# Row operands of a graph network's Strassen products: state halves transposed by the DMA engines instead of by TensorE

## The edit

The four sums are formed on the transposed state (feature layout) by VectorE, from `state_t` into `xsum`, which takes the place of a diagonal matrix that is no longer needed. ScalarE and VectorE split the new state and the sums into fp16 halves in that same layout, in a buffer `turn` of 28 blocks of 128 x 128: 8 blocks (256 KB) for portion 0, 20 blocks (640 KB) for portion 1. SyncE issues one transposing DMA for each portion, `turn` to `xop`, 32 in all. TensorE's transposes, the bank they used and ScalarE's copy out of it are removed. `turn` is one buffer: a chunk's `rows_hi` waits until both transposes of the chunk before it have landed. For the last chunk of a step, portion 0 is now split ahead of the sixth gate tile's activation. `load_group(1, 1)` is issued after step 0's transposes.

```diff
-        xop = ....rearrange("p (x s m f) -> p x s m f", x=NX, s=2, m=PAIRS)
+        xop = ....rearrange("p (c b f) -> p c b f", c=CH, f=P)
-        stg = pq_words[:, 0:slot_words].rearrange("p (b n) -> p b n", b=8)
+        turn = pq_words[:, 0:NX * 2 * P].bitcast(F16)
+        xsum = diag_words[:, :].rearrange("p (i m n) -> p i m n", i=4, m=2)
+        turn_blocks = (slice(0, 8), slice(8, 28))
@@ sync
+            def turn_rows(n):
+                for f in range(2):
+                    sp.wait_ge(s_xl, 2 * n + f + 1)
+                    if f == 0:
+                        need(sp, s_p4, 4 * (n // CH))
...
+                    bs = turn_blocks[f]
+                    sp.dma_start(xop[:, n % CH, bs, :], turn[:, bs.start * P:bs.stop * P], transpose=True) \
+                        .then_inc(s_turn[f], 16)
             load_group(1, 0)
+            for c in range(CH):
+                turn_rows(c)
...
             load_group(1, 1)
             for t in range(1, STEPS):
                 for g in range(4):
...
                         load_group(t + (g + 2) // 4, (g + 2) % 4)
+                if t < LAST:
+                    for c in range(CH):
+                        turn_rows(CH * t + c)
@@ scalar
-            def bring_rows(n, f):
-                act.wait_ge(s_tr, 2 * n + f + 1)
-                nc.scalar.copy(blocks, tr_bank[:, :]...).then_inc(s_nat, 1)
             def rows_hi(n, f):
                 if f == 0:
+                    act.wait_ge(s_new, FT * n + 1)
+                    for part in range(2):
+                        need(act, s_turn[part], 16 * n)
+                    nc.scalar.activation(turn[:, 0:4 * P], new[:, 0, :], ACT.Identity, scale=SIGX).then_inc(s_xh, 1)
                 else:
+                    act.wait_ge(s_new, FT * n + 2)
+                    nc.scalar.activation(turn[:, 8 * P:10 * P]..., new[:, 1, :]..., ACT.Identity, scale=SIGX)
                     act.wait_ge(s_xs, n + 1)
-                nc.scalar.activation(xop[:, xs, 0, 2 * c:2 * c + 2, :], stg[:, bs, :], ACT.Identity, scale=SIGX)
+                    nc.scalar.activation(turn[:, 12 * P:20 * P]..., xsum, ACT.Identity, scale=SIGX).then_inc(s_xh, 1)
@@ scalar, gates
+                    if t < LAST and c == CH - 1 and gi == 4:
+                        rows_hi(n, 0)
@@ vector, row_sums: the same four operations
-                b11, b12, b21, b22, s1, s2, s3, s4 = [stg[:, i, :] for i in range(8)]
+                b = [state_t[:, f, cols(n % CH)].rearrange("p (m e n) -> p e m n", m=2, e=2) for f in range(FT)]
+                s1, s2, s3, s4 = [xsum[:, i] for i in range(4)]
@@ tensor
             def first_group(t):
-                transposes(n, 0)
-                pe.wait_ge(s_xl, 2 * n)
+                pe.wait_ge(s_turn[0], 16 * n)
                 product(bank_a, g, X11, M11, early, final=False)
+                pe.wait_ge(s_turn[1], 16 * n)
                 product(bank_b, g, XS2, MT2, early, final=False)
-                transposes(n, 1)
                 product(bank_e, g, XS1, MT1, early, final=False)
-                pe.wait_ge(s_xl, 2 * n + 1)
+                pe.wait_ge(s_turn[0], 16 * (n + 1))
                 product(bank_a, g, X11, M11, late, first=False).then_inc(s_p1, 1)
                 product(bank_c, g, XS4, M22, early, final=False)
                 product(bank_a, g, X12, M21, every, first=False).then_inc(s_p2, 1)
-                pe.wait_ge(s_xl, 2 * n + 2)
+                pe.wait_ge(s_turn[1], 16 * (n + 1))
                 product(bank_b, g, XS2, MT2, late, first=False).then_inc(s_p6, 1)
-            def transposes(n, f): ...
```

More of the change, by code:

```diff
@@ L86, in gnn_program @@
         xop_words = sb("xop_words", [P, NX * PAIRS * P], F32)
-        xop = xop_words[:, :].bitcast(F16).rearrange("p (x s m f) -> p x s m f", x=NX, s=2, m=PAIRS)
+        xop = xop_words[:, :].bitcast(F16).rearrange("p (c b f) -> p c b f", c=CH, f=P)
         state_n = xop_words[:, 0:JT * D].bitcast(F16).rearrange("p (j s f) -> p j s f", j=JT, s=2)
@@ L124, in gnn_program @@
         ident = sb("ident", [P, P], F16)
-        ident32 = sb("ident32", [P, P], F32)
         ones = sb("ones", [P, P], F16)
@@ L140, in gnn_program @@
         gate_bank = bank[4:7]
-        tr_bank = bank[7]
         kept = nc.dram_tensor("kept_operands", (2 * 2, P, PAIRS, NX * CW // 4), F32, kind="Internal").ap()
@@ L151, in gnn_program @@
         s_cast = sem("s_cast")
-        s_const0, s_const, s_id32 = sem("s_const0"), sem("s_const"), sem("s_id32")
+        s_const0, s_const = sem("s_const0"), sem("s_const")
         s_mx, s_mall = sem("s_mx"), sem("s_mall")
@@ L176, in gnn_program @@
         s_sph, s_spl = sem("s_sph"), sem("s_spl")
-        s_tr, s_nat = sem("s_tr"), sem("s_nat")
+        s_turn = [sem("s_turn0"), sem("s_turn1")]
         s_xs, s_xc, s_xh, s_xl = sem("s_xs"), sem("s_xc"), sem("s_xh"), sem("s_xl")
@@ L194, in pq_slot, with operand_block @@
             return c if t == 0 else 2 + c % 2
+        def operand_block(xo, part, mm):
+            if xo in (X11, X12):
+                return 4 * part + 2 * mm + (1 if xo == X12 else 0)
+            if xo == X22:
+                return 8 + 2 * part + mm
+            return 12 + 8 * part + 2 * (xo - XS1) + mm
+        turn_blocks = (slice(0, 8), slice(8, 28))
         def p0_bank(c, f):
@@ L285, in load_group @@
                     sp.dma_start(slot_w[d][:, ms, :], kept[g][:, ms, :]).then_inc(s_slot[d], 16)
+            def turn_rows(n):
[3 more added lines that the diff above has]
+                        need(sp, s_p4, 4 * (n // CH))
+                        if n == 0:
+                            sp.wait_ge(s_p0, 2 * CH)
+                            for i in range(3):
+                                sp.wait_ge(s_kept_a[i], 16 * len(range(i, RING_A, 3)))
+                    bs = turn_blocks[f]
+                    sp.dma_start(xop[:, n % CH, bs, :], turn[:, bs.start * P:bs.stop * P], transpose=True) \
+                        .then_inc(s_turn[f], 16)
             store_raw(0)
@@ L309, in _ @@
                         load_group(t + (g + 2) // 4, (g + 2) % 4)
+                if t < LAST:
+                    for c in range(CH):
+                        turn_rows(CH * t + c)
+            sp.wait_ge(s_xl, 2 * CH * LAST)
             sp.dma_start(b2_all, o2_b.partition_broadcast(P)).then_inc(s_b2, 16)
@@ L329, in _ @@
                                     pattern=[[-1, P]], channel_multiplier=1).then_inc(s_const, 1)
-            pool.wait_ge(s_const, 2)
-            nc.gpsimd.tensor_copy(ident32[:, :], ident[:, :]).then_inc(s_id32, 1)
             pool.wait_ge(s_mx, 1)
@@ L404, in split_hi @@
                     .then_inc(s_sph, 1)
-            def bring_rows(n, f):
-                act.wait_ge(s_tr, 2 * n + f + 1)
[L408 to L411, removed]
             def rows_hi(n, f):
                 c = n % CH
+                new = state_t[:, :, cols(c)]
                 if f == 0:
[L416 to L420, removed]
-                else:
+                    act.wait_ge(s_new, FT * n + 1)
+                    for part in range(2):
+                        need(act, s_turn[part], 16 * n)
+                    nc.scalar.activation(turn[:, 0:4 * P], new[:, 0, :], ACT.Identity, scale=SIGX).then_inc(s_xh, 1)
+                else:
+                    act.wait_ge(s_new, FT * n + 2)
+                    nc.scalar.activation(turn[:, 8 * P:10 * P].rearrange("p (m n) -> p m n", m=2),
+                                         new[:, 1, :].rearrange("p (m e n) -> p e m n", m=2, e=2)[:, 1],
+                                         ACT.Identity, scale=SIGX)
                     act.wait_ge(s_xs, n + 1)
-                xs, bs = (slice(0, 2), slice(0, 2)) if f == 0 else (slice(2, NX), slice(3, 8))
-                nc.scalar.activation(xop[:, xs, 0, 2 * c:2 * c + 2, :], stg[:, bs, :], ACT.Identity, scale=SIGX) \
-                    .then_inc(s_xh, 1)
+                    nc.scalar.activation(turn[:, 12 * P:20 * P].rearrange("p (i m n) -> p i m n", i=4, m=2),
+                                         xsum, ACT.Identity, scale=SIGX).then_inc(s_xh, 1)
             def gate_act(n, gi):
@@ L461, in gates @@
                         rows_hi(CH * t + moves[gi - 1][0], 1)
[L462 to L466, removed]
+                    if gi in moves and moves[gi][1] == 0:
+                        rows_hi(CH * t + moves[gi][0], 0)
+                    if t < LAST and c == CH - 1 and gi == 4:
+                        rows_hi(n, 0)
                     if t == 0 and gi == 3 and c + 1 < CH:
@@ L556, in _ @@
                 n = CH * t - 1
-                bring_rows(n, 0)
-                rows_hi(n, 0)
-                bring_rows(n, 1)
                 rows_hi(n, 1)
@@ L756, in rows_lo @@
                 c = n % CH
-                xs, bs = (slice(0, 2), slice(0, 2)) if f == 0 else (slice(2, NX), slice(3, 8))
+                new = state_t[:, :, cols(c)]
                 dve.wait_ge(s_xh, 2 * n + f + 1)
```

(27 more changed lines are left out.)

## The program it belongs to

```python
Af, AfT = A.astype(f32), A.astype(f32).T          # 2048 x 2048, about 0.8% ones
state = x                                         # 2048 x 256
for _ in range(5):
    s_in, s_out = state @ in_W.T + in_b, state @ out_W.T + out_b
    a_in, a_out = Af @ s_in, AfT @ s_out
    a = concat([a_in, a_out, state])              # 2048 x 768
    r, z = sigmoid(a @ r_W.T + r_b), sigmoid(a @ z_W.T + z_b)
    h = tanh(concat([a_in, a_out, r * state]) @ h_W.T + h_b)
    state = (1 - z) * state + z * h
out = layernorm(x + tanh(state @ o1_W.T + o1_b) @ o2_W.T + o2_b)
```

## Where the time went without the edit

| | |
|---|---|
| time, median of 3 runs | 1045.94 us |
| the profiled execution, its own time | 1046.88 us |
| its span in the trace | 1044.9 us |
| TensorE busy | 1019.8 us (98%) |
| VectorE busy | 592.2 us (57%) |
| ScalarE busy | 415.6 us (40%) |
| GpSimd busy | 37.7 us (4%) |
| mean share of granted TensorE clock | 0.991 |
| TensorE's share of the chain that ended last | 94% |
| DMA traffic | 119.63 MB, 114 GB/s on average |

### Its profile

One profiled execution on the slowest core, in us unless ns is written; L12 is line 12 of the kernel. 1 busy time (PEld: TensorE's weight loads), 2 busy tenths in 40 slices (PEclk: granted clock), 3 DMA queues, 4 the chain that ended last, 5 costly groups with the idle time before them and its releaser, 6 DMA issues.

```text
span 1044.9 us, 11717 instructions
## 1 busy us (share of the span) xinstructions
PE 1019.8 (98%) x4776; PEld 473.5 (45%) x4776; DVE 592.2 (57%) x920; ACT 415.6 (40%) x555; POOL 37.7 (4%) x44
## 2 busy tenths in 40 slices
PE   7999999999999999999999999999999999999994
PEld 3444444444444444444444444444444444444442
DVE  4999867894344347544433664354347434446756
ACT  3656665552143136413411662142146314322442
POOL 0311000000000000000000000000000002001100
PEclk8999999999999999999999999999999999999997
DMA  9998980104430330033003301410330035001101
GB/s 337 394 413 340 393 304 21 41 21 161 150 132 1 131 152 1 1 141 141 1 0 141 141 1 40 174 69 1 141 141 1 1 141 186 1 1 41 41 1 40
DMA packets 28869, 119.63 MB, mean 114 GB/s; under 512 B 2064, under 2 KB 17040, under 8 KB 20624
## 3 DMA queue, kind: packets, MB, share of 16 engines
q1 hardware_dynamic: 25968, 109.98, 27.5%
q0 software_dynamic: 2304, 8.39, 2.0%
q10 hardware_dynamic: 544, 0.52, 0.1%
HBM read 102.11 MB, written 16.78 MB: 114 GB/s over the span
## 4 chain that ended last, share of the span: by engine, by line
PE 94%; DVE 2%; ACT 1%; DMA 1%; issue 1%; SPq 1%; ACTq 0%; DVEq 0%
PE bank L1191 44%; PE bank L1103 36%; PE bank L1046 11%; PE bank L1204 1%; DMA tmp<-in_adj 1%; PE bank L1235 1%; PE bank L1216 1%; SPq L245 0%; DVE areg L903 0%; DVE pq_words L942 0%; DVE ln_st L895 0%; ACT pq_words L511 0%; ACT areg L579 0%; ACT areg L377 0%; PE bank L1086 0%
## 5 line engine op out<-in xcount | busy, mean ns | idle before, releaser
L1103 PE MATMUL bank<-areg,xop_words 128*128 128x512 fp8e4 x1792 | 390.5, 379 | 1.1 <-DVE pq_words L942 1.1
L1191 PE MATMUL bank<-pq_words,w 128*128 128x512 f16 x1440 | 327.8, 379 | 0.0
L1103 PEld LDWEIGHTS bank<-areg,xop_words 128*128 128x128 f16 x1792 | 174.7, 98 | 212.1 <-DVE pq_words L942 3.1
L1191 PEld LDWEIGHTS bank<-pq_words,w 128*128 128x128 f16 x1440 | 140.9, 98 | 168.6 <-DVE pq_words L968 0.2
L432 ACT ACTIVATE tmp<-bank,bias_sb,scal 128x512 f32<-128x512 f32 x120 | 93.2, 777 | 204.6 <-PE bank L1191 204.3
L511 ACT ACTIVATE pq_words<-pq_words 128x512 f16<-128x512 f32 x48 | 30.2, 630 | 236.8 <-DVE pq_words L954 140.6
L777 DVE SCALAR_TENSOR_TENSOR bank<-deg_words,vdeg,bank 128x512 f32<-128x512 f16 x120 | 90.0, 753 | 55.8 <-ACT bank L446 54.6
L1191 PE MATMUL bank<-split,w 128*128 128x512 f16 x480 | 116.7, 379 | 1.9 <-issue 1.9
L1046 PE MATMUL bank<-areg,xop_words 128*128 128x512 fp8e4 x512 | 113.7, 385 | 3.4 <-ACT areg L377 3.4
L446 ACT ACTIVATE bank<-deg_words,vdeg 128x512 f32<-128x512 f16 x120 | 82.7, 691 | 5.2 <-DVE deg_words L752 1.5
L1046 PEld LDWEIGHTS bank<-areg,xop_words 128*128 128x128 f16 x512 | 50.7, 99 | 65.9 <-issue 7.4
(11 more groups left out here) (119 smaller groups left out, 618.1 us busy)
## 6 DMA issues: line engine op xcount, KB each, us to landing
areg<-kept_operands SPq DMA_DIRECT2D x32, 1792.0 KB, 10.7
tmp<-in_adj SPq DMA_DIRECT2D x16, 1024.0 KB, 7.0
tmp<-in_adj_t SPq DMA_DIRECT2D x16, 1024.0 KB, 8.2
kept_operands<-xop_words POOLq DMA_DIRECT2D x11, 512.0 KB, 8.1
areg<-in_x SPq DMA_DIRECT2D x8, 512.0 KB, 7.9
kept_operands<-areg SPq DMA_DIRECT2D x4, 1024.0 KB, 9.5
kept_operands<-tmp POOLq DMA_DIRECT2D x5, 512.0 KB, 3.2
pq_words<-in_gate_w SPq DMA_DIRECT2D x6, 384.0 KB, 5.8
```

What stands on the lines that cost most here:

```text
L1103: last = nc.tensor.matmul(dst[:, :], xop[:, xo, part, m, :], slot8[g % 2][:, m, mo, :], start=first and m == pairs[0] and part == 0, stop= ...
L1191: last = nc.tensor.matmul(dst[:, :], w16[:, k, wp, feat(gi)], rhs, start=False, stop=i == KT - 1 and (wp, xp) == PASSES[-1], skip_group_ch ...
```

## A guess before measuring

TensorE, 98% busy, was taken to bound the kernel where the change acts: 1045.9 - 14.1 (displaced by transposes) - 0.9 (transposes' waits for the new state) + 1 (small waits) = 1031.9, say 1032 us; range 1029 to 1061 us.

## Timing with the edit

The edit hardly moved the run time (-0.43%).

The changed kernel takes 1041.8 us, the median of ten runs (1038.88 to 1044.41), where the kernel before takes 1045.74 us in ten runs beside it (1043.77 to 1050.23). The ratio is 0.9957, 95% interval 0.9944 to 0.9971: 0.43% faster, about 4.5 us (the two medians lie 3.9 us apart), where about 14 us (1.3%) had been forecast. The direction was right and the size was not. That 1041.8 us lies inside the range of 1029 to 1061 us is no merit of the account: the range reached so far up for slow transfers, which did not come.

The account below looks back on a forecast made before the run.

Parts of the forecast that it names:

- slow transfers: Transposing DMAs running well below the plain rate, 640 KB taking 14 us; the case behind the upper end, slower given 0.30.
- What the removed transposes are worth: On TensorE at the seam between steps: 32 groups of four transposes displace 0.44 us each, 14.1 us.
- The tight place it watched: First group of a step: late operands wanted 7.8 and 14.7 us after its start, leaving each transpose about 8 us.
- no wait: In the first group, TensorE would not wait for the late operands' transposing DMAs, 640 KB taking 4 to 6 us.
- How fast the transposes are: Transposing DMAs as fast as plain loads at 167 KB per us; 640 KB in 4 to 6 us with start-up.
- The way to the other side: 640 KB takes 14 us, four first groups wait 6 us each, gates as much; some 30 us, 1062 us; slower 0.30.
- Its third part: In the gates: ScalarE, held by the single buffer, holds them back as much again as the first groups' 6 us waits.
- The step that failed: In the gates: ScalarE may wait a few us for the single buffer, within three gate banks' slack; 1 us allowed.
- 1 us of small waits: Allowance of 1 us added to the forecast time, given after ScalarE's possible single-buffer waits in the gates.

## Afterwards

### Why the prediction missed the size

**The main cause.** About 14 us of gain were forecast and about 4.5 us came. The new kernel holds ScalarE in front of a chunk's first split until both transposes of the chunk before have landed, and once a step that wait outlasts the slack of the gates' pipeline. In steps 1 to 3 ScalarE sat 6.5, 6.5 and 7.6 us before the split of chunk 1. TensorE then idled 2.0, 2.0 and 3.1 us for the seed of a gate bank, and ran below full clock behind two of the three, which cost 3.1 us more. Together this made the three steps 10.8 us longer than they had to be. With the wait cut to what the data need (each portion for its own transpose) and every DMA kept, the kernel took 1032.4 us, ratio 0.986 (0.984 to 0.988), and each step 190.5 us, where the changed kernel's steps took 192.7, 194.4 and 195.2 us and those of the kernel before 194.0 us. This is shown, and it is shown a second way: with the wait kept but the 640 KB transpose issued about 2 us sooner, ScalarE waited 4.3 us at that place, TensorE was not held in these steps, and the kernel took 1032.0 us.

**What the removed transposes are worth: right.** The prediction took 0.44 us for a group of four from the starts of the matmuls, 14.1 us in all, and not the 19.3 us that the row gave as busy. With each transpose done twice in the kernel before, a step grew by 3.49 us for eight groups, 0.436 us each, or 14.0 us for 32. In the timed runs that kernel took 12.1 us more (10.3 to 13.9).

**The tight place it watched, the late operands of the first group: right in the outcome, not in the room it gave.** The prediction had the last chunk's two splits done at about the group's start and 6.5 us after it, which left 256 KB and 640 KB about 8 us each until TensorE wants them, 7.8 and 14.7 us after the start. TensorE waited once for such a transpose, 0.3 us. But the single buffer held ScalarE here too, so the splits came late. At the seam from step 1 to 2 (start us, us, engine, line [idle before]; the group, ScalarE's first split, the end of the second split on VectorE):

```profile
426.04 16.57 PE L1134 MATMUL bank<-areg,xop_words 128*128 128x512 fp8e4 x76
...
428.13 0.72 ACT L441 ACTIVATE pq_words<-state_t,scal 128x512 f16<-128x512 f32 x1 [4.27 <-DMA xop_words<-pq_words]
...
434.17 1.28 DVE L787 SCALAR_TENSOR_TENSOR pq_words<-diag_words,scal,pq_words 128x1024 f16<-128x1024 f32 x1
```

With VectorE's part the first split ended at 429.6, so the two ended 3.6 and 9.4 us after the group's start. That left 4.2 and 5.3 us for transposes that landed in 3.0 and 4.8 us: "no wait" held here by 1.2 and 0.5 us.

**How fast the transposes are: right in the size that was used, partly by luck.** The estimate was 4 to 6 us for 640 KB, from the 167 KB per us of one plain load; chunk 0's in step 1 was issued at about 396.0 and had landed at about 400.9. The plain loads go out two at a time, though, and moved 400 to 460 GB/s together, while the transpose moved some 215 GB/s: it ran at about half the plain rate and was still faster than the rate that had been taken for plain. The Trainium skill, "Advanced Engine Details and Errata", section "X-Bar Transpose (TRN2)", says that transposing DMAs are as fast as regular ones. By the rates just given they are not here, and the measurement decides.

**The way to the other side.** The prediction's rival, which ended at 1062 us, had 640 KB take 14 us, each first group wait 6 us and ScalarE, held by the single buffer, hold the gates back as well. Its transfers and its waits in the first groups did not come. Its third part did, with transfers of 4.8 us. It was tied to slow transfers, and so it had no place in the forecast of 1032 us. Nor do its 30 us follow from its parts, as four waits of 6 us and as much again in the gates would be 48 us. That the range, 1029 to 1061 us, holds 1041.8 us is luck: its upper end stands for those slow transfers.

**The step that failed** is the sentence "In the gates ScalarE may wait a few us for the single buffer, within the slack of three gate banks", priced with 1 us of small waits. It was not worked out, though the order of the work stood in the program and the landing time, 4 to 6 us, in the prediction itself. The last low half of portion 1 is not ready when ScalarE comes to the buffer again: VectorE makes it only after the state split of the next chunk and ends 1.5 us after ScalarE is free, and 4.9 us of DMA follow. That makes the 6.5 us. The slack can be read from the waits: 6.5 us held TensorE 2.0 us and 7.6 us held it 3.1 us, so it is about 4.5 us, and the 4.3 us of the kernel with the earlier issue did not hold it. The term "1 us of small waits" measured 10.8 us, 7.1 us of it idle time of TensorE and 3.1 us the lower clock. With the wait mended the ratio was 0.986, which makes 1031.3 us of the 1045.94 us of the kernel before, where 1032 us had been forecast; so nothing else in the sum needs a correction that these runs could show.

**What the DMAs cost otherwise: nothing measurable.** With the wait mended, the kernel with the transposes of steps 1 to 3 left out altogether took 1031.6 us, ratio 0.9859 against 0.9860 with them.

**What stays open.** ScalarE's wait in step 3 was 7.6 us and in steps 1 and 2 6.5 us; the transpose waited for in step 3 took 5.9 us to land where the other two took 4.8 to 4.9 us. Its movement stood still for about 1.2 us in the middle, as the DMA share from 783 to 790 us in 40 slices shows; why is not known.

```profile
DMA  0000000199999999999900000039999900000000
```

Why the clock fell behind the 2.02 us wait of step 2 and not behind the equal one of step 1 is open too.

### What to carry to other kernels

When work leaves the engine that sets the time for an asynchronous one, look for where a buffer is given back, not only for where the result is used: an in-order engine that waits for a buffer holds up everything queued behind it, and the wait shows in the trace two engines away from its cause. Add up, for that wait, how long after the waiting engine is free the last producer ends, and the transfer's landing time, and set the sum against the slack (here 1.5 us and 4.9 us against about 4.5 us). Where one buffer has parts that are freed at different times, let each writer wait for its own part alone: here this one line was worth about 10 us, more than twice what the change as made had won.

### What the runs showed of the hardware

A transposing DMA between two places of the core's own memory moved 0.66 MB as 2,592 packets of about 256 bytes, and while it ran it moved some 215 GB/s at a DMA share of 0.9. This is the trace after, from 395.9 to 401.1 us in 40 slices: the DMA share in tenths and the GB/s of each slice, the count of packets, and the issue with its us to landing.

```profile
DMA  0000000000599999999999999999999997100000
GB/s 0 0 0 0 0 0 0 0 0 0 114 234 219 221 209 213 199 211 217 221 215 217 215 226 217 219 215 215 217 219 224 217 201 150 22 0 0 0 0 0
DMA packets 2592, 0.66 MB, mean 126 GB/s; under 512 B 2592, under 2 KB 2592, under 8 KB 2592
...
xop_words<-pq_words SPq DMA_TRANSPOSE x1, 4.8
```

The plain loads between 376 and 391 us, two together, reached 400 to 460 GB/s in most slices of 1.35 us, about twice as much. Some 3 us of the 4.8 us are movement; the other part is start-up before and landing after. A transpose of 256 KB landed in 3.0 us where it ran by itself, so 384 KB more took 1.8 us more.

A wait of 2 to 3 us of TensorE, which had been busy without a break until then, was followed in two of three cases by a stretch at a lower granted clock: 0.59 on average over the 4 us from 599 to 603 us, between the levels of 1.2 GHz and 2.4 GHz. In step 2 a wait of 2.02 us cost the step 3.9 us in the end, in step 1 the same wait cost 2.2 us. In the same stretch, steps 1 to 3, the kernel before, the one in which each portion waits for its own transpose and the one with the earlier issue, whose TensorE had no such waits, show a granted clock of 1.00. Near the end all six profiled kernels have the same wait of 2.69 us, and behind it the last 24 matmuls took 2.78 us in four of them, 4.42 us in the kernel before and 4.11 us in the one with the transposes of steps 1 to 3 left out. So a wait of 2 to 3 us cost a lower clock in four of nine cases, and its length did not tell which.
